# First feed-forward matrix in f32 with the convolution reading PSUM, in a two-layer vision tower

## The edit

- The quantised input is multiplied by the token's scale again, in f32, before it is transposed, so the matmul result needs no scale. The multiplication of each unit by VectorE falls away.
- Input, its transposes and the ternary first matrix are f32 and not bf16. The matrix shares its memory with two attention buffers, so it is made later, in the attention loop.
- ScalarE and VectorE read the unit's PSUM banks themselves. There are three pairs of banks, the third is the pair that con_mix used, and con_mix is built after the last unit.
- VectorE makes the first tap in 11 units. In units 8, 9, 10, 12 and 14 ScalarE makes it, and GpSimd adds it, now after VectorE's last tap.

```diff
@@ -54,11 +54,10 @@
 DOWN_BLOCKS = {2 * HC - 3.5: (0, 1), 2 * HC - 3: (2,), 2 * HC - 2.5: (3,), 2 * HC - 2: (4, 5), 2 * HC - 1.5: (6, 7)}
 
 
-DVE_TAPS = (2, 4, 6, 15)
+POOL_UNITS = (8, 9, 10, 12, 14)
 POOL_TILES = [1, 3, 4, 5, 7, 8]
 ACT_TILES = [7, 8]
 SCALE_BATCHES = [(0, NTOK // 2 // P), (NTOK // 2 // P, 6), (6, NT)]
-MIX_AFTER = (3, 5, 7, 9)
 TILES_AFTER = {3: LN_GROUPS[2], 6: LN_GROUPS[3]}
 
 TRIPLES = [(c, 3 * k, min(3, 8 - 3 * k)) for c in range(2) for k in range(3)]
@@ -80,8 +79,8 @@
     return sems["q2_ok"], sum(i not in ACT_TILES for i in range(j + 1))
 
 
-def pool_taps_before(n):
-    return sum(k not in DVE_TAPS for k in range(n))
+def pool_units_before(n):
+    return sum(k in POOL_UNITS for k in range(n))
 
 
 def pair_blocks(stage):
@@ -108,7 +107,6 @@
         h = sb("h", [P, NT, D])
         u = sb("u", [P, NT, D])
         xT = sb("xT", [P, DC, NTOK])
-        xTb = xT[:, 0, :].bitcast(BF16).rearrange("p (c t) -> p c t", c=DC)
 
         def projection_bank(j):
             return rows[j % 2][:, 0:D]
@@ -122,6 +120,10 @@
             size = (UP_PARTS[1][1] - UP_PARTS[1][0]) // 2
             return [wide[:, 2 * ((n + 1) % 2) + q, 0:size] for q in range(2)]
 
+        def unit_banks(n):
+            banks = [wide[:, 0:2, :], wide[:, 2:4, :], rows_pair[:, :, :]][n % 3]
+            return banks.rearrange("p q (i t) -> p (q i) t", i=GI)[:, :, 0:T]
+
         def state_bank(j):
             return rows[(j + 1) % 2][:, 0:D]
@@ -191,7 +191,7 @@
 
         w_qkv = sb("w_qkv", [P, 3, DC, D])
         w_o = sb("w_o", [P, DC, D])
-        w1q = sb("w1q", [P, DC, HID], BF16)
+        w1q = view(region_v, 0, DC, HID)
         w2q = sb("w2q", [P, HC, D], BF16)
         fb = sb("fb", [P, DC, D])
         cf = sb("cf", [P, DC, D])
@@ -205,11 +205,10 @@
         ones = sb("ones", [P, P])
         scan_mask = sb("scan_mask", [P, 2 * GT])
         vbd = [sb(f"vbd{i}", [P, DC, 4, 8 * (DK + 1)]) for i in range(2)]
-        vbd4 = sb("vbd4", [P, DC, 4, 8 * (DK + 1)])
-        vm4 = sb("vm4", [P, DC, 4, P])
+        vm4 = view(region_v, 0, DC, 4, P)
+        vbd4 = view(region_v, 1024, DC, 4, 8 * (DK + 1))
         sm4 = sb("sm4", [P, H, 32])
         inv_rows = sb("inv_rows", [P, NTOK])
-        identb = sb("identb", [P, P], BF16)
         powers = sb("powers", [P, 2, T])
         powers_d = sb("powers_d", [P, 3, T])
         stat = sb("stat", [P, 2, 6])
@@ -456,7 +455,7 @@
                     ins = ts(u[:, j, :], u[:, j, :], q_sc[:, 2, j:j + 1], ROUND, ALU.mult, ALU.add)
                 step(ins)
                 for j in range(lo, hi):
-                    inc(ts(xq[:, j, :], u[:, j, :], ROUND + 127.0, ROUND, ALU.min, ALU.subtract), "xq_ok")
+                    inc(ts(u[:, j, :], u[:, j, :], ROUND, q_sc[:, 3, j:j + 1], ALU.subtract, ALU.mult), "xq_ok")
 
             for j in range(NT):
                 dve.wait_ge(S["wo_ps"], j + 1)
@@ -469,27 +468,15 @@
             quantise(2)
 
 
-            def dequantise(n):
-                half = n // HC
-                dve.wait_ge(S["f1_ps"], n + 1)
-                if n >= 3:
-                    dve.wait_ge(S["f1_y"], n - 2)
-                if n % HC == 0:
-                    dve.wait_ge(S["xq_t"], HALF_TILES[half])
-                if n == 0:
-                    dve.wait_ge(S["mx_up"], 4)
-                inc(tt(conv_a[n % 3].rearrange("p (q t) -> p q t", q=2), wide[:, 2 * (n % 2):2 * (n % 2) + 2, 0:GT],
-                       inv_rows[:, 2 * GT * half:2 * GT * (half + 1)].rearrange("p (q t) -> p q t", q=2), ALU.mult), "f1_a")
-
             def convolve(n):
                 m = n % HC
-                a = conv_a[n % 3].rearrange("p (i t) -> p i t", t=T)
+                a = unit_banks(n)
                 y = conv_y[n % 3].rearrange("p (i t) -> p i t", t=T)
-                if n in DVE_TAPS:
-                    dve.wait_ge(S["f1_y0"], n + 1)
+                dve.wait_ge(S["f1_y0"], n + 1)
+                if n in POOL_UNITS:
+                    dve.wait_ge(S["f1_t"], pool_units_before(n) + 1)
+                else:
                     step(stt(y[:, :, 1:T], a[:, :, 0:T - 1], cw[:, m, 0:1], y[:, :, 1:T], ALU.mult, ALU.add))
-                else:
-                    dve.wait_ge(S["f1_y1"], pool_taps_before(n) + 1)
                 inc(stt(y[:, :, 0:T - 1], a[:, :, 1:T], cw[:, m, 2:3], y[:, :, 0:T - 1], ALU.mult, ALU.add), "f1_y")
 
             def largest(batch, piece=0, pieces=1):
@@ -528,11 +515,7 @@
                 dve.wait_ge(S["f2_h"], n)
                 stats(j)
 
-            dequantise(0)
-            dequantise(1)
             for n in range(2 * HC):
-                if n + 2 < 2 * HC:
-                    dequantise(n + 2)
                 convolve(n)
                 if n == 1:
                     quantise(3)
@@ -661,7 +644,7 @@
             sp.dma_start(con_bias[:, 1, :], d["down_bias"].broadcast_to([P, D])).then_inc(S["ld_rows"], 16)
 
             sp.wait_ge(S["ssm_ps"], 8)
-            sp.wait_ge(S["w_ok"], 2)
+            sp.wait_ge(S["w_ok"], 1)
             sp.dma_start(up_e[:, :, 0:D + 1], d["w_exp"].rearrange("p (b n) -> p b n", b=HC)).then_inc(S["ld_up"], 16)
             at_f = 0
             for s in range(LOGB):
@@ -926,7 +909,7 @@
                 if i == 0:
                     pe.wait_ge(S["ld_con"], 16)
                     pe.wait_ge(S["xm_down"], 1)
-                    pe.wait_ge(S["bf_w"], 4)
+                    pe.wait_ge(S["f1_y"], 2 * HC - 1)
                 if i >= 2:
                     pe.wait_ge(S["cm_ok"], i - 1)
                 for k in range(2):
@@ -943,10 +925,9 @@
                     pe.wait_ge(S["xq_ok"], j + 1)
                     if j >= 2:
                         pe.wait_ge(S["xq_t"], j - 1)
-                    tb = turn[j % 2][:, 0:P].bitcast(BF16)
                     for c in range(DC):
-                        pe.transpose(tb[:, c * P:c * P + P], xq[:, j, c * P:c * P + P], identb[:, :])
-                    inc(mm(turn[j % 2][:, 256:256 + P], q_sc[:, 3, j:j + 1].broadcast_to([P, P]), ident, start=True, stop=True), "xq_ps")
+                        ins = pe.transpose(turn[j % 2][:, c * P:c * P + P], u[:, j, c * P:c * P + P], ident)
+                    inc(ins, "xq_ps")
 
             def expand(n):
                 half, m = divmod(n, HC)
@@ -954,12 +935,14 @@
                 if n == 0:
                     pe.wait_ge(S["wo_h"], NT)
                     pe.wait_ge(S["w_ok"], 2)
-                if n >= 2:
-                    pe.wait_ge(S["f1_a"], n - 1)
+                if n == 2:
+                    pe.wait_ge(S["bf_w"], 4)
+                if n >= 3:
+                    pe.wait_ge(S["f1_y"], n - 2)
                 for q in range(2):
                     g = 2 * half + q
                     for k in range(DC):
-                        ins = mm(wide[:, 2 * (n % 2) + q, 0:GT], w1q[:, k, m * P:m * P + P], xTb[:, k, g * GT:(g + 1) * GT],
+                        ins = mm(unit_banks(n)[:, q * GI:(q + 1) * GI], w1q[:, k, m * P:m * P + P], xT[:, k, g * GT:(g + 1) * GT],
                                  start=k == 0, stop=k == DC - 1)
                 inc(ins, "f1_ps")
@@ -1035,6 +1016,8 @@
                     inc(ins, "cf_ps")
 
 
+            for i in range(4):
+                mix_con(i)
             magnitude_turn(1)
             project(0)
             project(1)
@@ -1171,8 +1154,6 @@
                             act.wait_ge(S["qk_cos"], i - 1)
                             act.wait_ge(S["qk_swapped"], i - 1)
                         inc(act.activation(qk_raw[i % 2], wide[:, 2 * a:2 * a + 2, 0:GT], ACT.Copy), "qk_raw")
-                        if g == 0 and a == 0:
-                            ternary(0)
                     else:
                         v4 = rows_pair[:, :, 0:GT].rearrange("p c (i t) -> p c i t", t=T)
                         for r in range(4):
@@ -1247,12 +1228,16 @@
                 if n + 1 < STEPS:
                     values(n + 1, 0)
                     values(n + 1, 1)
+                if n == FIRST + 2:
+                    act.wait_ge(S["o_ps"], FIRST + 1)
+                    ternary(0)
             out_evacuate(STEPS - 2)
             out_evacuate(STEPS - 1)
 
             normalise(1, 0)
             normalise(1, 1)
 
+            act.wait_ge(S["w_ok"], 2)
             for i in range(4):
                 c, half = divmod(i, 2)
                 act.wait_ge(S["mx_up"], i + 1)
@@ -1267,30 +1252,32 @@
             def taps(n):
 
                 m = n % HC
-                act.wait_ge(S["f1_a"], n + 1)
+                act.wait_ge(S["f1_ps"], n + 1)
                 act.wait_ge(S["cw_ok"], 1)
                 if n >= 3:
                     act.wait_ge(S["f1_h2"], n - 2)
-                ins = act.activation(conv_y[n % 3], conv_a[n % 3], ACT.Identity, bias=conv_b[:, m:m + 1], scale=cw[:, m, 1:2])
-                if n in DVE_TAPS:
-                    inc(ins, "f1_y0")
-                    return
-                if pool_taps_before(n) >= 2:
```

(45 more changed lines are left out.)

## What the kernel has to compute

```python
def act_quant(x):
    scale = 127.0 / clip(max(abs(x), axis=-1, keepdims=True), 1e-05)
    return clip(round(x * scale), -128, 127) / scale

def weight_quant(w):
    scale = 1.0 / clip(mean(abs(w)), 1e-05)
    return clip(round(w * scale), -1, 1) / scale

def ffn0(x, w1, conv_w, conv_b, w2):      # D_MODEL 256, D_HIDDEN 1024
    h = act_quant(x) @ weight_quant(w1).T                     # tokens x 1024
    h = conv1d(h.T, conv_w, pad 1, depthwise, 3 taps) + conv_b  # over the 36 tokens of an image
    h = silu(h).T
    return act_quant(h) @ weight_quant(w2).T
```

## The kernel as it stood

| | |
|---|---|
| median of 3 runs | 330.71 us |
| profiled execution, its time | 330.07 us |
| its span | 327.8 us |
| PE (TensorE) busy | 245.1 us, 75% |
| DVE (VectorE) busy | 212.7 us, 65% |
| ACT (ScalarE) busy | 140.9 us, 43% |
| POOL (GpSimd) busy | 110.1 us, 34% |
| mean granted TensorE clock | 0.87 |

### Profiler output for the unedited kernel

One profiled execution on the slowest core, in us unless ns is written; L12 is line 12 of the kernel. 1 busy time (PEld: TensorE's weight loads), 2 busy tenths in 40 slices (PEclk: granted clock), 3 DMA queues, 4 the chain that ended last, 5 costly groups with the idle time before them and its releaser, 6 DMA issues.

```text
span 327.8 us, 5306 instructions
## 1 busy us (share of the span) xinstructions
PE 245.1 (75%) x2035; PEld 182.6 (56%) x2035; DVE 212.7 (65%) x394; ACT 140.9 (43%) x271; POOL 110.1 (34%) x152
## 2 busy tenths in 40 slices
PE   4999899608778979674441626675567999999996
PEld 3788777406566768552220414454353556778885
DVE  0287669857976938979689889979689760001111
ACT  1022597704555763696785620045305255350000
POOL 1041236270300003331353335387969674000000
PEclk9999999966997999978575555589977899999999
DMA  6986006100460000000000900000400000001001
GB/s 210 417 336 200 0 1 190 52 17 2 78 181 6 5 2 0 2 1 0 0 0 0 127 4 0 0 0 0 127 2 0 0 1 3 0 0 34 32 32 48
DMA packets 10341, 17.30 MB, mean 53 GB/s; under 512 B 1869, under 2 KB 7501, under 8 KB 9805
## 3 DMA queue, kind: packets, MB, share of 16 engines
q1 hardware_dynamic: 10316, 16.97, 17.6%
HBM read 13.69 MB, written 1.18 MB: 45 GB/s over the span
## 4 chain that ended last, share of the span: by engine, by line
PE 43%; DVE 28%; DMA 8%; ACT 7%; issue 7%; POOL 5%; SPq 2%; ACTq 0%; DVEq 0%
PE rows L1114 9%; PE wide L1092 8%; DMA region_e<-in_up 5%; DVE region_r L493 4%; DVE inv_rows L500 3%; PE turn L726 3%; DMA region_x<-in_x 3%; DVE region_r L481 3%; PE rows L1034 3%; PE rows L726 2%; PE rows L815 2%; DVE region_r L567 2%; PE wide L803 1%; DVE region_r L564 1%; DVE stat L298 1%
## 5 line engine op out<-in xcount | busy, mean ns | idle before, releaser
L1124 ACT ACTIVATE u<-h,shift,rstd 128x256 f32<-128x256 f32 x36 | 19.3, 593 | 46.1 <-POOL shift L1400 46.1
L629 DVE TENSOR_TENSOR u<-rows,h 128x256 f32<-128x256 f32 x9 | 3.8, 425 | 53.7 <-PE rows L1114 53.7
L1092 PE MATMUL wide<-xT,w_up 128*128 128x320 f32 (+1 forms) x96 | 35.8, 520 | 0.6 <-ACT xT L1131 0.6
L1114 PE MATMUL rows<-region_e,region_h 128*128 128x256 f32 x144 | 31.2, 379 | 0.0
L1114 PEld LDWEIGHTS rows<-region_e,region_h 128*128 128x128 f32 x144 | 27.4, 190 | 3.8
L1456 POOL TENSOR_TENSOR region_r<-region_r 128x560 f32<-128x560 f32 x12 | 17.0, 1420 | 31.6 <-ACT region_r L1280 31.5
L1394 POOL TENSOR_SCALAR rs<-mv 128x2 f32<-128x2 f32 (+2 forms) x15 | 5.4, 362 | 63.3 <-DVE mv L299 63.0
L1092 PEld LDWEIGHTS wide<-xT,w_up 128*128 128x128 f32 x96 | 18.9, 202 | 12.5 <-issue 7.8
L1356 ACT ACTIVATE region_h<-wide,up_bias 128x512 f32<-128x512 f32 (+1 forms) x16 | 11.8, 739 | 19.6 <-PE wide L1092 19.5
L962 PE MATMUL wide<-xT,w1q 128*128 128x288 bf16 x64 | 14.6, 383 | 7.2 <-DVE region_r L481 6.5
L726 PE MATMUL rows<-region_w,region_x 128*128 128x256 f32 x60 | 16.3, 435 | 4.9 <-DMA region_w<-in_w_tok 4.9
(11 more groups left out here) (194 smaller groups left out, 586.2 us busy)
## 6 DMA issues: line engine op xcount, KB each, us to landing
region_x<-in_x SPq DMA_DIRECT2D x9, 384.0 KB, 11.2
out<-u SPq DMA_DIRECT2D x9, 128.0 KB, 1.7
region_e<-in_w_exp SPq DMA_DIRECT2D x1, 1028.0 KB
w_up<-in_w SPq DMA_DIRECT2D x1, 1024.0 KB, 9.0
region_e<-in_w SPq DMA_DIRECT2D x1, 1024.0 KB, 11.2
region_e<-in_ssm SPq DMA_DIRECT2D x1, 1024.0 KB
region_r<-region_e SPq DMA_DIRECT2D x8, 128.0 KB
region_e<-in_w_con SPq DMA_DIRECT2D x1, 1024.0 KB, 5.0
```

The source lines that it names most:

```text
L1092: ins = mm(bank, w_up[:, k, m * P:m * P + P], xT[:, k, t0 + q * size:t0 + (q + 1) * size], start=k == 0, stop=k == DC - 1)
L1114: ins = mm(rows[j % 2][:, 0:D], h2[:, m, j * P:j * P + P], con_w[:, m, :], start=m == 0, stop=m == HC - 1)
L1124: inc(act.activation(u[:, j, :], h[:, j, :], ACT.Identity, bias=shift[:, j:j + 1], scale=rstd[:, j:j + 1]), "lnq_x" if s == 1 else "ln_x")
```

## Expected

The prediction took VectorE to bound the sixteen-unit stage, with TensorE taking up part of the saving. It summed 330.7 - 8.5 (stage) + 1.8 (ternary copy in the attention loop) = 324.0 us, range 318.5 to 330.0.

## On the chip

The edit saved 1.3% of the run time.

The changed kernel takes 326.73 us, the median of 4 runs (324.73 to 328.79), against 330.69 us, the median of 4 runs of the kernel before: 4.0 us less. The ratio is 0.987 with a 95% interval of 0.982 to 0.992. All medians here are over every run of a kernel, while the ratios leave out the few runs in the slower state of the chip.

The account below looks back on a forecast made before the run.

Parts of the forecast that it names:

- VectorE sets the pace before: In the sixteen-unit stage before the change, VectorE is nearly always busy (9.33 of 10.00 us, later 5.00 of 5.00).
- VectorE gives back 8.5 us: In the stage, VectorE loses 12.0 us of dequantisations, gains 5.5 us of taps, and saves about 2 us through faster taps.
- TensorE takes part of it: In the stage, TensorE's f32 matmuls take 2.1 us a unit, 33.2 us for sixteen, against 1.5 us for two taps.
- The stage ends 8.5 us sooner: From the units' first matmul to the reduction after the last unit: about 43 us instead of 51.5, so -8.5.
- The con mix, built after the last unit, hides behind the reduction: After the sixteen units, building the con mix is hidden by the next reduction; no time was added for it.
- ScalarE's ternary copy of the first matrix costs 1.8 us in the attention: The copy, 1.99 us of ScalarE, enters the attention loop, where ScalarE is late on the chain: +1.8 us.
- The granted clock stays low and the kernel ends near 341 us: Rival for the stage: clock stays 0.50, 4.2 us for half the units, about 17 us later; slower-by-over-1% chance 0.12.

## Review

### Why the prediction was right in direction and why the gain is 4 us and not 7

The forecast was 324.0 us, range 318.5 to 330.0; 326.73 us was measured. The main cause of the gain is the sixteen multiplications by the token scale that left VectorE. With one multiplication of 0.75 us put back into each unit, and all else as changed, the stage, from the first matmul of the sixteen units to the reduction behind the last of them, grew from 44.65 to 53.20 us, and the kernel took 334.4 us, 1.009 of the kernel before. Nothing of the gain was left.

- **VectorE sets the pace before: right, read from two windows.** Over the whole stage VectorE was less busy than in those: 23.11 of the 29.05 us up to the first large reduction (the first piece of the largest magnitudes, nine units into the stage) and 20.08 of the 21.76 us behind it. After the change it is 15.50 of 20.26 us and 17.55 of 19.39 us, so 10.1 us of the 11.2 us by which the two stretches shrank are VectorE's busy time.
- **VectorE gives back 8.5 us: right, slightly low.** Its 12.0 us of multiplications went, and its taps grew from 19.4 us (16.2 + 3.2) to 21.6 us, 9.8 us net. The taps grew by 2.2 us and not by the 3.5 us of the forecast (5.5 - 2): all 27 took 0.80 us. Only one of them lay wholly beside a GpSimd addition, and it took 0.80 us too.
- **TensorE takes part of it: right, and misplaced.** The forecast added TensorE's 2.1 us a unit over all sixteen units, with extras, to 43 us. Matmuls of one unit did take 2.0 to 2.1 us, and with the units in bf16 the stage was 38.75 us, so f32 costs 5.9 us. But 2.95 us of this is the start alone, 2.84 us lie between it and the first large reduction, and 0.11 us behind that: there VectorE sets the pace, and four more taps for it cost 2.98 us.
- **The stage ends 8.5 us sooner: 6.9 us measured.** This term was mis-sized, by the stalls most of all. The forecast had 2 us for TensorE's stalls behind the three large reductions and 3 us from the last matmul to the end; TensorE waited 2.08, 1.26, 0.46 and 0.98 us there for VectorE, 4.8 us, and the end took 3.9 us (185.66 to 189.57). The 2 us for the restart at a lower clock were right: the clock was 0.53 from 145 to 149 us, and the first unit needed 4.13 us (144.92 to ScalarE's first tap at 149.05) instead of 2.03. The transposes and scale rows within the stage took 1.9 us and not 3. By stretches, the first tap came 5.00 us after the first matmul, against 0.70 us before for VectorE's first instruction; the next stretch gave 8.8 us and the last 2.4 us: -8.8 - 2.4 + 4.3 = -6.9 us.
- **The con mix, built after the last unit, hides behind the reduction: held.** From the reduction behind the last unit to the first addition of the output it was 106.5 us before and 107.0 us after, and 105.6 to 107.0 us in the six other traces.
- **ScalarE's ternary copy of the first matrix costs 1.8 us in the attention: 2.7 us measured.** With the copy in the loop the stretch from the sixth attention step to the output projection took 14.34 us in the mean of five traces, behind the loop 11.51 and 11.72 us, before 11.49 us. Moved behind the attention it costs nothing that the traces show: run side by side, the kernels took 323.1 us against 326.5 us. The forecast counted the copy's own time. It left out that TensorE waits 1.93 us for ScalarE because of it, instead of 0.21 us, and then runs its transposes at a lower clock, four of them in 1.07 us instead of 0.62 us.
- **The granted clock stays low and the kernel ends near 341 us: did not happen.** TensorE was busy for 24.73 of 25.00 us in the first part of the stage, at a mean of 0.92. The second part ran at 1.00 although TensorE was busy for only 13.62 of its 19.00 us, with waits of up to 2.08 us.

The two mis-sized terms give the result: the forecast had -8.5 + 1.8 = -6.7 us, the traces give -6.9 + 2.7 = -4.2 us, and the medians are 4.0 us apart. The interval of the ratio allows 2.6 to 5.9 us, so that the two agree to 0.2 us is in part luck.

The profiled execution differs by 1.1 us only, 326.7 against 327.8 us of span. By its marks that is +2.3 us up to the sixth attention step, +2.8 us to the output projection, +0.2 us to the first unit, -6.9 us in the stage and +0.5 us behind it. The first +2.3 us is taken as variation: the reciprocal of the sixth attention step lay at 111.89 us before and between 110.31 and 114.19 us in the seven traces of kernels that have the changed program up to there, at 111.92 us in the mean. That also bears out that the ternary copy's old place was free.

How the rest of the stage's first half divides was not isolated. Even with the multiplications put back, that stretch took 23.93 us against 29.05 us before, 5.1 us less. VectorE was busy for 22.03 and 23.11 us of it, so 4.0 us of the 5.1 are idle time that went. The trace before shows VectorE waiting 2.76 us for the matmuls of a unit that TensorE had queued behind a con mix piece, which waited 4.10 us for a ScalarE copy, and 1.00 us for a GpSimd tap. The first of these, in rows of the kernel before:

```profile
159.40 2.08 PE L934 MATMUL rows<-region_e,mix_down 128*128 128x256 f32 x4 [4.10 <-ACT region_e L1264]
...
162.47 0.76 DVE L481 TENSOR_TENSOR region_r<-wide,inv_rows 128x576 f32<-128x576 f32 x1 [2.76 <-PE wide L962]
```

No run took the third pair of banks away or put the con mix back, so the shares of these stay open.

### What to carry to other kernels

Work that leaves the bounding engine pays in full only where that engine still bounds afterwards: make the sum stretch by stretch, with the pace of the next engine in each, and with its start at the lower clock. Before a copy is moved into a loop, look whether its engine is on the chain there, and count the pause of TensorE and what its clock does behind it; the same 1.99 us cost 2.7 us in the loop and nothing in the wait right behind it. A change that saves vector work by a dearer matmul type can be split: with only the units' type taken back to bf16, the saving of the multiplications stayed and the stage became another 5.9 us shorter, at some loss of exactness.

### What the runs showed of the hardware

Taps that read one operand from PSUM were not slowed by a GpSimd addition beside them. Before, with both inputs in SBUF, a tap that began during GpSimd's addition took 1.80 us, against 0.79 us for one alone:

```profile
155.67 1.86 POOL L1456 TENSOR_TENSOR region_r<-region_r 128x560 f32<-128x560 f32 x1 [5.07 <-ACT region_r L1280]
...
156.34 1.80 DVE L493 SCALAR_TENSOR_TENSOR region_r<-region_r,cw 128x560 f32<-128x560 f32 x1
```

After, with the banks read directly, the one tap wholly beside an addition took 0.80 us, and those beside one in the other traces 0.79 or 0.80 us:

```profile
186.38 1.39 POOL L1440 TENSOR_TENSOR region_r<-region_r 128x560 f32<-128x560 f32 x1 [2.81 <-DVE region_r L480]
...
186.78 0.80 DVE L479 SCALAR_TENSOR_TENSOR region_r<-wide,cw,region_r 128x560 f32<-128x560 f32 x1 [0.48 <-ACT region_r L1260]
```

The Trainium skill, SBUF — State Buffer, "Who interferes with whom", has this rule: a VectorE instruction with two SBUF inputs contends with a GpSimd instruction that reads SBUF, one with at most one SBUF input, outside the two-port modes, does not. These rows agree, 1.80 us against 0.80 us.

The four f32 calls of a unit took 2.10 us (163.82 to 165.92 us) where the four bf16 calls of the same 288 columns took 0.65 us before (144.97 to 145.62 us), 0.52 us against 0.16 us a call, both at a granted clock of 1.00. The Trainium skill, FP8 and Floating Point Precision, "TensorE Precision Notes", says that true f32 makes four passes through the array. The time per call did not grow by four: the ratio measured here is 3.2.

TensorE has a pause in the attention loop, near 100 us, that no semaphore explains, and its length varies: 2.74 us in the profiled execution of the changed kernel, 0.82 us in the kernel with the late copy, whose program is the same up to there. The two rows, the changed kernel's and then the other's:

```profile
102.04 0.46 PE L786 MATMUL wide<-region_x,region_h 32*32 32x72 f32 x6 [2.74 <-issue]
```

```profile
99.89 0.32 PE L786 MATMUL wide<-region_x,region_h 32*32 32x72 f32 x6 [0.82 <-issue]
```

The mean clock from 97 to 108 us was 0.69 in the first and 1.00 in the second, and the sixth reciprocal 3.6 us apart. Over the seven traces with the changed program up to there the pause runs from 0.54 to 2.74 us, and the three shortest (0.54, 0.82 and 1.09 us) go with the three earliest reciprocals (110.31, 110.62 and 111.42 us). That it makes the variation between the runs without a trace is not shown. What the pause waits for stays open; the 1 MB load of the con matrix was issued 4 to 6 us before it in both traces (95.13 and 93.29 us) and took about 5 us.
